# Four layers on eight cores: another order of the stages on all four engines, and other PSUM banks

## What was changed

The instructions stay the same. Each engine's list of stages is permuted, and `BANK_USES` is written anew for all eight banks. In L0 both tiles' scores now come first. In L1 the second tile's queries and keys, and their rotary part on VectorE, come ahead of more of the first tile's attention, while projections of the later layers (`m_k`, `m_v`) go to other gaps; `setup_media` goes from the start to the end of L1. GpSimd's key spreads and low parts are interleaved otherwise. In the last MLP the halves of the first tile change places on TensorE and ScalarE. The diff, cut:

```diff
 BANK_USES = {
-    "A0": [("k0.2", 1, 1), ("v0.2", 1, 1), ("s0", 1, 1), ("cq", 0, 1), ("ct0", 0, 1), ("cd", 0, 1), ("gu0", 0, 1),
-         ("down", 0, 1), ("q0.2", 1, 1), ("k1.3", 1, 1), ("v0.3", 1, 1), ("v1.3", 0, 1)],
...
+    "A0": [("s", 1, 1), ("mc", 0, 2), ("shares", 0, 1), ("k1.2", 1, 1), ("t0", 0, 1), ("pv0", 0, 1), ("v1.2", 0, 1),
+         ("cpv0", 0, 1), ("cd", 0, 1), ("ct0", 1, 1), ("gu0", 1, 1), ("xT.2", 0, 1), ("t0.2", 0, 1), ("pv1.2", 0, 2),
+         ("wo.2", 1, 1), ("w2.2", 0, 1), ("s1.3", 0, 1), ("t1.3", 0, 1), ("t0.3", 1, 1), ("x2T.3", 1, 1)],
...
         @block.tensor
...
             l0_memory(0)
             l0_memory(1)
             l0_scores(0)
+            l0_scores(1)
             l0_gate_x(0)
             l0_probs(0)
+            l1_ckv(1)
             l0_read(0)
             setup_rope(0)
-            l0_scores(1)
+            l0_probs(1)
             l0_gate(0)
+            l0_read(1)
             m_k(2, 1, 0)
             setup_shares(0)
-            l0_probs(1)
-            l0_read(1)
             l0_gate_x(1)
             l0_gate(1)
             m_v(2, 1, 1)
+            m_k(2, 0, 0)
             m_k(2, 1, 1)
             l1_xT(0)
-            m_k(2, 0, 0)
+            l1_ckv(0)
             l1_qk(0, 0)
             l1_qk(0, 1)
-            l1_ckv(1)
-            m_k(2, 0, 1)
-            l1_ckv(0)
+            l1_v(0)
             l1_qT(0, 0)
-            l1_v(0)
+            l1_xT(1)
             l1_qT(0, 1)
-            l1_xT(1)
-            m_v(2, 0, 0)
+            m_v(2, 1, 0)
+            l1_qk(1, 0)
             l1_s(0, 0)
             l1_s(0, 1)
             l1_qk(1, 1)
-            l1_qk(1, 0)
-            m_v(2, 1, 0)
+            m_v(2, 0, 0)
+            l1_v(1)
+            m_k(2, 0, 1)
+            l1_qT(1, 0)
             l1_pT(0, 0)
-            l1_v(1)
             l1_pT(0, 1)
+            l1_qT(1, 1)
             l1_pv(0, 0)
-            l1_qT(1, 0)
             l1_pv(0, 1)
             l1_dense(0, 0)
             l1_dense(0, 1)
-            l1_qT(1, 1)
             l1_s(1, 0)
             l1_s(1, 1)
             l1_x2T(0)
             l1_cq(0)
             m_v(2, 0, 1)
+            l1_pT(1, 0)
             l1_cs(0, 0)
             l1_cs(0, 1)
-            l1_pT(1, 0)
             l1_pT(1, 1)
             l1_pv(1, 0)
             l1_pv(1, 1)
             l1_dense(1, 0)
+            l1_dense(1, 1)
             l1_cpT(0, 0)
-            l1_dense(1, 1)
             l1_cpT(0, 1)
+            l1_cpv(0, 0)
             l1_cpv(0, 1)
-            l1_cpv(0, 0)
+            l1_x2T(1)
             l1_cd(0)
-            l1_x2T(1)
             l1_cq(1)
...
             m_wo(3, 1, 0)
             m_wo(3, 1, 1)
+            m_w1(3, 0, 0)
+            m_x2T(3, 1)
             m_w1(3, 0, 1)
-            m_x2T(3, 1)
-            m_w1(3, 0, 0)
             m_w1(3, 1, 1)
             m_w1(3, 1, 0)
...
         @block.scalar
...
             setup_masks()
             l0_memory(0)
+            l0_memory(1)
             setup_gates()
             l0_exp(0)
+            l0_exp(1)
             l0_probs(0)
-            l0_memory(1)
             l0_context(0)
-            l0_exp(1)
+            l0_probs(1)
             l0_tanh(0)
-            l0_probs(1)
+            l0_context(1)
             l0_squares(0)
-            l0_context(1)
+            m_k(2, 1, 0)
             l1_squares(0, 0)
             l0_tanh(1)
             l1_rows(0, 0)
             l0_squares(1)
+            m_v(2, 1, 1)
+            l1_ckv(1)
+            l1_squares(1, 0)
+            l1_ckv(0)
+            l1_rows(1, 0)
             m_k(2, 0, 0)
+            l1_kT(0)
+            l1_v(0)
+            l1_qT(0)
             m_k(2, 1, 1)
-            l1_squares(1, 0)
-            m_v(2, 1, 1)
-            l1_rows(1, 0)
-            l1_ckv(1)
-            l1_kT(0)
-            l1_qT(0)
-            l1_v(0)
-            l1_ckv(0)
-            m_k(2, 0, 1)
+            m_v(2, 1, 0)
             l1_s(0, 0)
-            m_k(2, 1, 0)
             l1_s(0, 1)
             m_v(2, 0, 0)
-            m_v(2, 1, 0)
+            l1_kT(1)
             l1_pT(0, 0)
             l1_pT(0, 1)
             l1_pv(0, 0)
+            w_high(2, 0)
             l1_pv(0, 1)
-            l1_kT(1)
+            m_k(2, 0, 1)
+            l1_qT(1)
             l1_v(1)
-            w_high(2, 0)
-            l1_qT(1)
             l1_squares(0, 1)
             l1_rows(0, 1)
...
+            m_gelu(3, 0, 0)
             m_gelu(3, 0, 1)
-            w_high(3, 14)
-            w_high(3, 15)
-            m_gelu(3, 0, 0)
+            m_gelu(3, 1, 0)
             m_gelu(3, 1, 1)
-            m_gelu(3, 1, 0)
...
         @block.vector
...
             setup_const()
             l0_max(0)
+            l0_max(1)
+            l0_normalise(0)
             setup_experts()
-            l0_normalise(0)
             setup_pos()
-            l0_max(1)
-            setup_rope(0)
             l0_normalise(1)
             l0_fused(0)
             l0_out(0)
+            setup_rope(0)
             setup_shares(0)
             l0_fused(1)
-            setup_media()
             l1_xT(0)
             l0_out(1)
             w_high(1, 0)
             w_high(1, 1)
+            w_high(1, 2)
             l1_rope(0, 0)
-            w_high(1, 2)
+            l1_rope(0, 1)
             w_high(1, 3)
-            l1_rope(0, 1)
+            l1_xT(1)
             l1_spread(0)
-            l1_xT(1)
+            l1_rope(1, 0)
             w_high(1, 4)
             w_high(1, 5)
             l1_s(0, 0)
             l1_s(0, 1)
             w_high(1, 6)
+            w_high(1, 7)
             l1_p(0, 0)
-            w_high(1, 7)
+            l1_rope(1, 1)
+            l1_p(0, 1)
+            l1_spread(1)
             w_high(1, 8)
-            l1_p(0, 1)
-            l1_rope(1, 0)
-            l1_rope(1, 1)
-            l1_spread(1)
             l1_dense(0)
+            w_high(1, 9)
             l1_s(1, 0)
             l1_s(1, 1)
             l1_p(1, 0)
-            w_high(1, 9)
-            w_high(1, 10)
             l1_p(1, 1)
             l1_cs(0, 0)
             l1_cs(0, 1)
...
             l1_down(0)
+            l1_gu(1, 0)
             m_rows(2, 0, 0)
-            l1_gu(1, 0)
             l1_gu(1, 1)
             l1_gu(1, 2)
             m_xT(2, 0)
+            setup_media()
             l1_down(1)
             m_rows(2, 1, 0)
...
         @block.gpsimd
...
             l1_rsqrt(0, 0)
             l0_rsqrt(1)
             w_low(1, 0)
+            l1_rsqrt(1, 0)
             w_low(1, 1)
-            l1_rsqrt(1, 0)
             w_low(1, 2)
             w_low(1, 3)
             l1_spread(0)
@@ -1654,65 +1654,65 @@
             w_low(1, 5)
             w_low(1, 6)
             w_low(1, 7)
+            l1_spread(1)
+            l1_cspread(0, 0)
+            l1_rsqrt(0, 1)
+            w_low(2, 0)
+            l1_cspread(0, 1)
             w_low(1, 8)
-            l1_cspread(0, 0)
-            l1_spread(1)
-            l1_rsqrt(0, 1)
-            l1_cspread(0, 1)
+            l1_cspread(1, 1)
+            w_low(2, 1)
+            w_low(1, 9)
+            w_low(1, 10)
+            l1_rsqrt(1, 1)
             l1_cspread(1, 0)
-            w_low(1, 9)
-            w_low(2, 0)
-            w_low(1, 10)
-            w_low(2, 1)
-            w_low(2, 2)
-            l1_rsqrt(1, 1)
-            l1_cspread(1, 1)
+            w_low(1, 11)
             l1_rsqrt(0, 2)
...
```

More of the change, by code:

```diff
@@ L781, in _ @@
             l1_gu(1, 1)
-            m_xT(2, 0)
             l1_gu(1, 2)
             l1_down(1, 0)
+            m_xT(2, 0)
             l1_down(1, 1)
@@ L792, in _ @@
             m_q(2, 1, 0)
+            m_k(3, 0, 0)
             m_q(2, 1, 1)
+            m_pT(2, 0, 0)
             m_s(2, 1, 0)
+            m_pT(2, 0, 1)
             m_s(2, 1, 1)
[L796 to L799, removed]
             m_pv(2, 0, 0)
+            m_pv(2, 0, 1)
+            m_v(3, 0, 0)
             m_pT(2, 1, 0)
-            m_pv(2, 0, 1)
+            m_wo(2, 0, 0)
             m_pT(2, 1, 1)
-            m_wo(2, 0, 0)
             m_wo(2, 0, 1)
@@ L807, in _ @@
             m_pv(2, 1, 1)
+            m_k(3, 1, 1)
+            m_wo(2, 1, 0)
+            m_x2T(2, 0)
+            m_wo(2, 1, 1)
             m_v(3, 1, 1)
[L809 to L812, removed]
+            m_w1(2, 0, 1)
+            m_v(3, 0, 1)
+            m_x2T(2, 1)
             m_w1(2, 0, 0)
             m_k(3, 0, 1)
-            m_x2T(2, 1)
-            m_w1(2, 0, 1)
             m_w1(2, 1, 0)
@@ L822, in _ @@
             m_xT(3, 0)
-            m_v(3, 0, 0)
+            m_k(3, 1, 0)
             m_w2(2, 1, 1)
@@ L828, in _ @@
             m_s(3, 0, 0)
-            m_v(3, 1, 0)
             m_s(3, 0, 1)
@@ L834, in _ @@
             m_pT(3, 0, 0)
-            m_v(3, 0, 1)
+            m_v(3, 1, 0)
+            m_pv(3, 0, 0)
+            m_pT(3, 0, 1)
             m_s(3, 1, 1)
-            m_pT(3, 0, 1)
-            m_pv(3, 0, 0)
             m_pv(3, 0, 1)
+            m_pT(3, 1, 0)
```

(156 more changed lines are left out.)

## The program it belongs to

```python
# L0: memory attention with a gate, then an RMS norm
mem = ctx @ W_mem.T
attn = softmax(x @ mem.T / sqrt(256))
context = attn @ mem
gate = sigmoid(concat([x, context]) @ W_gate.T + b_gate)
x = rmsnorm(x + gate * context) * norm_w
# L1: self-attention (16 heads of 16, rotary, causal), cross-attention (16 heads of 8), MLP; two experts chosen per token
q, k, v = split(where(vm, n(x) @ v_qkv, n(x) @ l_qkv))
x = x + where(vm, sdpa(rope(q), rope(k), v) @ v_dense, ... @ l_dense)
x = x + sdpa(n(x) @ cq_w, ctx @ ck_w, ctx @ cv_w) @ cdense_w
x = x + where(vm, v_mlp(n(x)), l_mlp(n(x)))            # silu(gate) * up, width 688
# L2 and L3, each: media attention (16 heads of 64), then a GELU MLP of width 1024
q = layernorm(x) @ Wq / 8;  k, v = split(ctx @ Wkv)
x = x + tanh(attn_gate) * (softmax(mask(q @ k.T)) @ v) @ Wo
x = x + tanh(ff_gate) * (gelu(layernorm(x) @ W1) @ W2)
```

## Baseline

| | before |
|---|---|
| device time, 2 runs (us) | 194.54 and 206.4, median 200.47 |
| profiled execution, its own time (us) | 192.73 |
| its span on the slowest core (us) | 190.9 (the eight cores: 187.1 to 190.9) |
| TensorE busy (us, share of the span) | 164.4 (86%) |
| VectorE busy | 121.4 (64%) |
| ScalarE busy | 120.0 (63%) |
| GpSimd busy | 94.8 (50%) |
| chain that ended last: TensorE, ScalarE, VectorE | 60%, 19%, 10% |

### Profiler output for the unedited kernel

One profiled execution on the slowest core, in us unless ns is written; L12 is line 12 of the kernel. 1 busy time (PEld: TensorE's weight loads), 2 busy tenths in 40 slices (PEclk: granted clock), 3 DMA queues, 4 the chain that ended last, 5 costly groups with the idle time before them and its releaser, 6 DMA issues.

```text
span 190.9 us, 4598 instructions; the slowest of 8 cores (187.1 to 190.9 us)
## 1 busy us (share of the span) xinstructions
PE 164.4 (86%) x1780; PEld 126.6 (66%) x1780; DVE 121.4 (64%) x269; ACT 120.0 (63%) x358; POOL 94.8 (50%) x92
## 2 busy tenths in 40 slices
PE   0599999999777666799999999999999999988694
PEld 0566688747412333587697688897897776867593
DVE  0040437698868952877679788749657658566831
ACT  2212358879858986885543168986958299954440
POOL 8910137987597648897778166095123100211400
DMA  5999999999900018000036700000000000000001
GB/s 85 268 301 339 331 335 317 327 323 328 287 31 0 0 46 288 2 3 0 3 98 223 234 3 0 3 3 2 0 3 0 3 0 3 0 3 0 0 3 55
DMA packets 4196, 20.30 MB, mean 106 GB/s; under 512 B 592, under 2 KB 1488, under 8 KB 2512
## 3 DMA queue, kind: packets, MB, share of 16 engines
q1 hardware_dynamic: 4176, 20.02, 33.3%
HBM read 19.75 MB, written 0.26 MB: 105 GB/s over the span
## 4 chain that ended last, share of the span: by engine, by line
PE 60%; ACT 19%; DVE 10%; issue 5%; DMA 3%; POOL 1%; SPq 0%; ACTq 0%; DVEq 0%
PE bank_C L373 13%; PE bank_D L373 13%; PE bank_A L373 12%; PE bank_B L373 10%; ACT e L946 5%; ACT vm L862 3%; DMA cst<-in_constants 3%; PE bank_D L502 2%; PE bank_D L650 2%; PE bank_B L650 2%; DVE e L1351 2%; ACT pT L862 1%; ACT km L862 1%; ACT at L862 1%; DVE y L1427 1%
## 5 line engine op out<-in xcount | busy, mean ns | idle before, releaser
L1636 POOL TENSOR_TENSOR wA<-wA 128x512 f16<-128x512 f32 x34 | 42.2, 1253 | 32.3 <-ACT wA L862 26.8
L1636 POOL TENSOR_TENSOR wB<-wB 128x512 f16<-128x512 f32 x16 | 18.9, 1188 | 8.8 <-ACT wB L862 8.8
L1600 POOL TENSOR_TENSOR stats<-stats,neghalf 128x1 f32<-128x1 f32 x16 | 9.0, 565 | 23.2 <-DVE stats L1226 22.5
L1351 DVE TENSOR_TENSOR e<-e,mx 128x512 f32<-128x512 f32 x16 | 14.6, 910 | 0.5
L862 ACT ACTIVATE wA<-wA 128x512 f16<-128x512 f32 x16 | 10.3, 648 | 1.9 <-POOL wA L1636 1.9
L1605 POOL TENSOR_SCALAR stats<-stats 128x1 f32<-128x1 f32 x8 | 2.1, 266 | 17.7 <-ACT pT L878 17.5
L1276 DVE TENSOR_REDUCE mx<-bank_B 128x1 f32<-128x128 f32 x2 | 0.6, 292 | 15.6 <-PE bank_B L373 15.6
L862 ACT ACTIVATE wB<-wB 128x512 f16<-128x512 f32 x16 | 9.8, 635 | 0.9 <-POOL wB L1636 0.8
L946 ACT ACTIVATE e<-bank_B,mx 128x64 f32<-128x64 f32 x32 | 9.6, 336 | 0.3 <-DVE mx L1336 0.3
L373 PE MATMUL bank_C<-k,wA 128*128 128x128 f16 x144 | 8.5, 219 | 0.0
L373 PE MATMUL bank_C<-wB,at 128*128 128x256 f16 x72 | 8.5, 273 | 0.0
(11 more groups left out here) (328 smaller groups left out, 474.9 us busy)
## 6 DMA issues: line engine op xcount, KB each, us to landing
wB<-in_w SPq DMA_DIRECT2D x5, 1024.0 KB, 32.9
wA<-in_w SPq DMA_DIRECT2D x5, 1024.0 KB, 17.5
wA<-in_w SPq DMA_DIRECT2D x2, 1536.0 KB, 11.5
wA<-in_w SPq DMA_DIRECT2D x1, 1792.0 KB, 27.8
wA<-in_w SPq DMA_DIRECT2D x2, 512.0 KB, 9.5
w<-in_w_gate SPq DMA_DIRECT2D x1, 512.0 KB, 7.2
wB<-in_w SPq DMA_DIRECT2D x1, 512.0 KB, 18.5
w<-in_w SPq DMA_DIRECT2D x1, 512.0 KB, 19.4
```

The source lines that it names most:

```text
L1351: nc.vector.tensor_tensor(heads(e[c][g][:]), heads(e[c][g][:]), mx[c][g][:, 0, :].unsqueeze(2).broadcast_to([P, NH // NC, S]), ALU.mult).t ...
L1600: nc.gpsimd.tensor_tensor(stats[g][:, 9:10], stats[g][:, 8:9], neghalf[:], ALU.pow).then_inc(sems["r"], 1)
L1636: nc.gpsimd.tensor_tensor(lo, loaded_chunk(n, i), hi, ALU.subtract).then_inc(s_split[n], 1)
```

## Expected

The prediction took TensorE as the bound where work is ready, dependencies elsewhere. Its gains, 1.5 + 1.0 - 0.5 + 0.3 = 2.3 us, off a mean of 193.6 us, gave 191.3 us, range 187.5 to 196.0.

## On the chip

The kernel after takes 185.66 us (median of 11 runs), the kernel before 193.43 us (10 runs). (In some runs, such as one of 208.13 us after, the cores of one half of the chip take far longer at a lower granted clock; such runs stand in the medians and are left out of the ratios.)

A forecast was written before the change was run, and what follows sets the result against it.

The forecast's parts named there:

- The room is in the attention of the second layer: Second layer's attention, 48 to 75 us: TensorE busy 18.91 of 27.00 us, leaving 8.1 us of gaps to shorten.
- two waits of 1.5 us together: Second layer: TensorE's 0.82 us for a bank and 0.66 us for the second tile's queries should both go.
- 1.0 us from fillers and key spreads: Second layer's attention: reordered key spreads and fillers may take away about 1 us more.
- 0.5 us for a projection ahead of the first tile's scores: Second layer: cost charged to the first tile's chain, with a 1.99 us projection now ahead of its scores.
- The diff gives them none: Last MLP: the diff gives no filler to its two layer norm waits, 1.27 and 1.44 us.
- the waits of 1.27 and 1.44 us in the last MLP: Last MLP: TensorE waits, claimed to be a layer norm's latency with no filler left.
- Behind this stage TensorE is full, 0.3 us: Behind the second layer's attention: TensorE full, as from 110 to 130 us, so only 0.3 us gained.
- The strongest way to the other side: First tile's chain delayed 2 to 3 us, not won back: about 196 us; slower by over 2% had chance 0.12.

## Looking back

### Why the prediction was wrong, point by point

**The outcome and its main cause.** The change took the kernel from 193.43 to 185.66 us, ratio 0.9617. The order of the first two layers up to the first MLP is the main cause: with it alone the kernel took 186.98 us (ratio 0.9703), 5.7 of the 7.4 us by the ratio. The larger part is the first layer's. With its order alone the kernel took 188.92 us (ratio 0.9805), 3.8 us less; TensorE no longer stays at or falls back to half rate there. The second layer's order, on top of it, brought the other 1.9 us. There the early second tile is needed, but it is not what wins: with the second tile's stages alone put back to late places in the new kernel, it took 191.4 us (ratio 0.9934 to the kernel before), as the first tile's cross-attention scores then came 4.2 us later after the layer's first transposes; yet the 2.8 us that the new order wins behind those scores were still won.

**"The room is in the attention of the second layer": right for half of the gain, and too small.** The prediction expected a net 2.0 us there: two waits of 1.5 us together, 1.0 us from fillers and key spreads, less 0.5 us for a projection ahead of the first tile's scores. The median core gained 3.4 us (from its first transposes to those ahead of the MLP, 48.7 us before and 45.3 after). Both named waits, 0.82 and 0.66 us, did vanish (the first was for the bank that held the second tile's keys, not its queries). The cost was there too, and larger: the first tile's scores came 11.4 us behind the first transposes instead of 10.5. The term that was mis-sized is the third, 1.0 us for fillers and key spreads in another order: with 1.5 us of waits won and 1.0 lost ahead of the scores, it is 2.9 us in what was measured. The prediction counted waits of TensorE one by one, and not what stood in the lists of the other engines between two stages of the first tile. Of the 3.4 us, 2.8 were won between the first tile's cross-attention scores and the transposes ahead of the MLP (17.1 us before, 14.3 after). In the kernel before, the second half of these scores waited 0.88 us for a bank that ScalarE still read for the second tile's softmax, and started 1.96 us behind the first half instead of 0.88. What makes the rest of the 2.8 us is open. The other 1.1 us were won ahead of the first tile's residual of self-attention. In the kernel before, ScalarE drained two value projections of the third layer, 1.55 us each, from 45.60 to 48.73 us, and copied the first tile's transposed probabilities only then, and the drains were 3% of the chain that ended last; with the first layer's list alone changed, which moves some such drains ahead, this stretch is already 1.1 us shorter. Between the residual and the scores 0.5 us were lost. In the new order what is won ahead of these scores hangs on the second tile's head start: with that tile late in the new kernel, VectorE idled 2.44 us for its keys, spread them and cast a weight until 50.01 us, the first tile's residual waited, TensorE's granted clock fell to 0.50 behind it on all eight cores, and the attentions took 49.6 us instead of 45.3.

**The first layer was left out of the sum: the step that failed most.** The prediction began at 48 us and put everything before it at nothing, without a reason. The first layer's order alone brought 3.8 us. The sign stood in the views of before: spans of 187.1 to 190.9 us for cores that do the same work, and matmuls of the same shape that took 0.52 us each on core 1 (2.07 us for four) where core 5 took 0.28 (1.13 for four). Of 16 cores in two profiled executions with the old order, 8 ran part of the first layer at half rate, where TensorE waited for one tile's softmax (busy 2.18 of 3.50 us on core 3, then a granted clock of 0.50), and took 19.1 to 21.6 us for the layer; the other 8 took 17.2 to 17.9, as all 32 cores did with the new order. The program ends with its slowest core, so a loss on half the cores is paid in nearly every run. Over 13 executions of the kernel before, a quarter of the cores' spans lie at 187.1 us or below and the slowest core of a run at 191.2 us (median); over 10 of the kernel after, 182.7 and 183.8 us. So 4.4 of the 7.4 us are won on cores that had lost little, and 3.0 are distance between the cores. That these 3.0 are the clock's is borne out by a kernel with extra matmuls in the old order: every core kept a granted clock of 1.000, and the distance fell from 4.1 to 1.5 us. (Not all of the clock was lost in the first layer: core 1 of the kernel before shows 0.50 from 74 to 76 us too.) Its time fell by no more than noise (ratio 0.9975), because the extra matmuls put off the first real one by 4.5 us. A second try, with four of them in the gaps alone, left a core at half rate (ratio 0.9994). So no run shows the clock's price in the time itself.

**"The diff gives them none": wrong for one of the two waits.** The prediction took the waits of 1.27 and 1.44 us in the last MLP for a layer norm's latency that nothing in the change touches. The 1.44 us were not bare latency. Two GpSimd subtractions, the last weight splits, ran beside VectorE's last writes, which took 1.26 and 0.54 us instead of 0.42 and 0.29. The change moves these splits forward. That edit alone shortens the stretch from the last layer norm's transposes to the end by 1.1 us. It was in the diff, on engines that the wait's row does not name. For the 1.27 us the prediction was right: that edit leaves it at 1.27 us. In the kernel after it is 0.52 us, but another of 0.58 us stands one group of matmuls ahead of it.

**"Behind this stage TensorE is full, 0.3 us": near in sum, wrong in its parts.** From the transposes ahead of the first MLP to those of the last layer the new order loses 2.2 us of its lead (6.0 to 3.8), where the old order behind the new front loses 0.9. In the last layer's attention it wins 1.8 us back: 0.4 us lost in all, where 0.3 were to be won. Against the kernel with the new order up to the first MLP and the old one behind it, the full change is 0.8 us ahead at the last residual, and the moved weight splits alone are worth 1.1 us; so the rest of the new order behind the first MLP wins nothing. A stretch with TensorE busy for 20.00 of 20 us hides little, but the other stretches were not of that kind. Why the new order loses in the first MLP and the third layer and gains in the last one was not tried.

**The strongest way to the other side did not come.** It said that the first tile's chain would be delayed by 2 to 3 us. The first tile's scores were late by 1.0 us against its transposes, and its residual already 1.1 us early.

### What to carry to other kernels

Before a reordering is judged, compare the cores: when equal programs spread by 2% in the profile, look for matmuls of one shape that take twice as long on some of them, and at what TensorE did before. A new order can be worth more by keeping TensorE busy where it starts than by any wait it removes, and the slowest core is the one that counts. In a stage where TensorE idles, read what the other engines do between two stages of the tile that leads: drains, softmaxes, key spreads and casts of other tiles and layers there can hold the leading tile back. GpSimd's work can cost VectorE time where both run, also when it is off the chain: 1.26 us for a subtraction that took 0.42 us without GpSimd's beside it.

### What the runs showed of the hardware that was not expected

A tiny VectorE operation can take as long as a GpSimd operation beside it. In the kernel after, core 1, the slowest, differs from core 7 by this (timelines of core 1, then core 7):

```profile
51.61 1.91 POOL L323 TENSOR_TENSOR k<-kcT,cst 128x1024 f32<-128x1024 f32 x1
51.61 1.93 DVE L1336 TENSOR_SCALAR mx<-mx 128x8 f32<-128x8 f32 x1
```

```profile
51.35 0.17 DVE L1336 TENSOR_SCALAR mx<-mx 128x8 f32<-128x8 f32 x1
51.43 1.91 POOL L323 TENSOR_TENSOR k<-kcT,cst 128x1024 f32<-128x1024 f32 x1
51.44 0.69 DVE L1347 TENSOR_REDUCE mx<-e 128x8 f32<-128x512 f32 x1
```

Eight elements per partition took 1.93 us when the key spread began at the same moment, and 0.17 us when it began 0.08 us later. Not every operation pays: the sum over 512 elements that followed on core 7, beside the same spread, took 0.69 us. The scores of cross-attention came 56.4 us into the execution on core 1 and at 54.8 us on the median core. The Trainium skill, "SBUF — State Buffer", in "Who interferes with whom", has GpSimd share one port pair with VectorE, which needs it in its two-port modes, as a lock that whoever issues first holds for the whole instruction; the 1.93 beside 1.91 us agree. A list worked out with mean durations can't see on which side of such a race a core falls.
